# Two head attentions of a decoder: where the rows' maxima are subtracted from the scores

## The edit

VectorE subtracts: after its reduction it adds the negated maxima to the scores and writes the result to SBUF, in a new pair of buffers `less`, and ScalarE's exponential reads that. The matmuls of `less_maximum` are gone, the maxima are f32 instead of bf16, and the score banks are free for TensorE once VectorE has subtracted (`shifted`), no longer after the exponential (`prob_ready`).

```diff
-        negmax = [sb(f"negmax{j}", [P, H], BF16) for j in range(2)]
+        negmax = [sb(f"negmax{j}", [P, H]) for j in range(2)]
+        less = [sb(f"less{j}", [P, H * S]) for j in range(2)]
...
-        read_by = {"score": prob_ready, "q": q_ready, "k": k_ready, "qk": q_ready, "v": v_ready}
+        read_by = {"score": shifted, "q": q_ready, "k": k_ready, "qk": q_ready, "v": v_ready}
...
-                def less_maximum(G, u):
-                    pe.wait_ge(maxed, TILES * G + u + 1)
-                    buf = buffer("score", u)
-                    for m in range(2):
-                        high = negmax[u % 2][:, m * HP:(m + 1) * HP].unsqueeze(2).to_broadcast([P, HP, S])
-                        i = pe.matmul(buf[:, m, :], core.ident_b[:, :], high, start=False, stop=True, skip_group_check=True)
-                    i.then_inc(shifted, 1)
...
-                        if runs(G, u):
-                            less_maximum(G, u)
...
                             act.wait_ge(shifted, TILES * G + u + 1)
-                            act.activation(prob[u % 2][:, :], buffer("score", u).rearrange("p m c -> p (m c)"), ACT.Exp)\
-                               .then_inc(prob_ready, 1)
+                            act.activation(prob[u % 2][:, :], less[u % 2][:, :], ACT.Exp).then_inc(prob_ready, 1)
...
                             dve.tensor_reduce(negmax[u % 2][:, :], buffer("score", u).rearrange("p m (h k) -> p (m h) k", k=S),
                                               AX.X, ALU.max, negate=True).then_inc(maxed, 1)
+                            dve.wait_ge(maxed, TILES * G + u + 1)
+                            if again(G) or u > 1:
+                                dve.wait_ge(prob_ready, TILES * G + u - 1)
+                            dve.tensor_tensor(less[u % 2][:, :].rearrange("p (h k) -> p h k", k=S),
+                                              buffer("score", u).rearrange("p m (h k) -> p (m h) k", k=S),
+                                              negmax[u % 2][:, :].unsqueeze(2).to_broadcast([P, H, S]), ALU.add).then_inc(shifted, 1)
```

## What the kernel has to compute

```python
Q, K, V = heads(x @ wq + bq), heads(x @ wk + bk), heads(x @ wv + bv)   # 16 heads of 8
scores = einsum('bqhd,bkhd->bhqk', Q, K) / sqrt(8)     # rotary: Q, K turned by position
scores = where(mask == 0, -1e9, scores)
attn = softmax(scores, axis=-1)                        # exp(s - max(s)) / sum
out = einsum('bhqk,bkhd->bqhd', attn, V).reshape(b, 64, 128)
x = layer_norm(x + out @ wo + bo)
```

## Baseline

| what | value |
|---|---|
| median of 3 runs | 2306.05 us |
| profiled execution, its own time | 2301.89 us |
| its span in the profile | 2300.1 us |
| TensorE (PE) busy | 1831.1 us, 80% |
| VectorE (DVE) busy | 1256.0 us, 55% |
| ScalarE (ACT) busy | 982.1 us, 43% |
| mean granted TensorE clock | 0.886 of full speed |

### One profiled run, no edit

The page is one execution under the profiler, slowest core; times in us unless marked ns, Lnnn a source line. Parts: engine busy times, 40 slices in busy tenths (PEclk is TensorE's granted clock), DMA queues, the critical chain, the costliest instruction groups (busy, mean ns, idle before and its releaser), DMA issues. The chain is left out here.

```text
span 2300.1 us, 45113 instructions
## 1 busy us (share of the span) xinstructions
PE 1831.1 (80%) x15381; PEld 1364.0 (59%) x15381; DVE 1256.0 (55%) x3994; ACT 982.1 (43%) x1719; POOL 604.7 (26%) x652
## 2 busy tenths in 40 slices
PE   5999998799999699598833999999577588871930
PEld 3676776477777477476622999999544344431720
DVE  4666665466666589456642333333389445541137
ACT  2454554356556244355521222222277365551213
POOL 0000000000000011027772333333212036564732
PEclk9999999899999899788856999999888698985975
DMA  3111110211111111001113666666321143301235
GB/s 135 35 36 35 34 36 11 67 36 43 50 36 29 46 63 62 33 33 60 52 46 119 191 190 191 190 194 189 115 57 53 45 122 90 91 21 33 80 95 151
DMA packets 157282, 183.57 MB, mean 80 GB/s; under 512 B 59897, under 2 KB 90213, under 8 KB 156922
## 3 DMA queue, kind: packets, MB, share of 16 engines
q1 hardware_dynamic: 140028, 157.87, 23.6%
q0 software_dynamic: 14848, 20.19, 2.7%
q10 hardware_dynamic: 2304, 4.20, 0.5%
HBM read 112.70 MB, written 37.98 MB: 66 GB/s over the span
## 5 line engine op out<-in xcount | busy, mean ns | idle before, releaser
L2077 POOL DMA_INDIRECT first_out<-gated_y,gated_xs x144 | 139.8, 971 | 282.3 <-DVE gated_y L2181 258.2
L2170 DVE TENSOR_TENSOR gated_hT<-psum,gated_gate 128x512 f32<-128x512 f32 x144 | 99.7, 692 | 207.8 <-PE psum L2113 207.8
L1691 POOL DMA_INDIRECT second_in<-second_ticket,second_index x128 | 125.4, 980 | 103.4 <-DVE second_index L1677 63.2
L2113 PE MATMUL psum<-gated_xT,gated_wg 128*128 128x256 f32 x576 | 149.9, 383 | 1.5 <-DMA gated_wu<-in_e_wu 1.5
L2113 PE MATMUL psum<-gated_xT,gated_wu 128*128 128x256 f32 x576 | 148.7, 381 | 0.0
L2125 PEld LDWEIGHTS psum<-gated_wd,gated_hT 128*128 128x128 f32 x1152 | 139.9, 192 | 4.9 <-DVE gated_hT L2170 1.3
L1691 POOL DMA_INDIRECT first_in<-first_rows,first_index x128 | 126.0, 984 | 62.0 <-issue 37.9
L2125 PE MATMUL psum<-gated_wd,gated_hT 128*128 128x128 f32 x1152 | 140.3, 275 | 0.9 <-DVE gated_hT L2170 0.9
L2155 ACT ACTIVATE gated_gate<-psum 128x512 f32<-128x512 f32 x144 | 86.0, 597 | 124.8 <-PE psum L2113 124.8
L2113 PEld LDWEIGHTS psum<-gated_xT,gated_wu 128*128 128x128 f32 x576 | 110.2, 191 | 15.3
L259 POOL TENSOR_TENSOR rotary_norm_rstd<-rotary_norm_var,half 128x4 f32<-128x4 f32 x16 | 16.2, 1010 | 386.4 <-DVE rotary_norm_var L214 386.4
(11 more groups left out here) (419 smaller groups left out, 4458.6 us busy)
## 6 DMA issues: line engine op xcount, KB each, us to landing
gated_wg<-in_e_wg SPq DMA_DIRECT2D x72, 256.0 KB, 3.1
gated_wu<-in_e_wu SPq DMA_DIRECT2D x72, 256.0 KB, 3.5
gated_wd<-in_e_wd SPq DMA_DIRECT2D x72, 256.0 KB, 2.8
gated_xs<-first_in SPq DMA_DIRECT2D x72, 130.0 KB, 2.4
recurrence_picks_rows<-first_out SPq DMA_DIRECT2D x16, 512.0 KB, 4.0
returned<-context_zeros SPq DMA_DIRECT2D x16, 512.0 KB
last_rows<-returned SPq DMA_DIRECT2D x16, 512.0 KB, 4.3
strided_cT<-in_ctx_last SPq DMA_DIRECT2D x16, 320.0 KB, 3.3
```

The source lines that it names most:

```text
L1691: pool.indirect_dma_start(array, bass.IndirectOffsetOnAxis(ap=self.index[q][j][:, k, t:t + 1].bitcast(U32), axis=0), what, None, **bounds) ...
L2077: pool.indirect_dma_start(returned, bass.IndirectOffsetOnAxis(ap=xs[u][:, t, D:D + 1].bitcast(U32), axis=0), y[u % 2][:, t, :], None, boun ...
L2113: r = pe.matmul(bank[:, k * BLOCK:(k + 1) * BLOCK], w[:, col:col + P], xT[u % 2][:, :], start=True, stop=True, skip_group_check=True)
L2170: dve.tensor_tensor(hT[u % 2][:, 2 * m:2 * m + 2, :].rearrange("p k q -> p (k q)"), up_bank(m), gate[m][:, :], ALU.mult).then_inc(h_ready, 1)
```

## Timing with the edit

The kernel now needs 1.7% more time.

The changed kernel takes 2346.07 us (2343.76 to 2348.1) beside 2305.32 us for the kernel before on the same chip: a ratio of 1.0174, 95% interval 1.0156 to 1.0192, slower by 40.75 us.

A forecast was written before the change was run, and what follows sets the result against it. It took TensorE as the limit in both head attentions before, with late VectorE work costing more than the removed matmuls save: +11 us rotary and +22 us self, say 30 us, for 2336 us, range 2295 to 2360.

The forecast's parts named there:

- TensorE is the limit before: Both head attentions: TensorE busy about 90 of 90 us; if it stayed the limit, removing 128 pairs at 0.44 saves 56 us.
- The subtraction takes 1.25 us: VectorE, each tile: subtracting 1024 elements from PSUM takes 1.25 us, giving VectorE 5.05 us a tile against TensorE's 5.2.
- The harm arises in the fourth tile: Fourth tile of a group: TensorE's transposes of the next x wait for VectorE's scaled heads, about +2.0 us in a rotary tile.
- VectorE reaches the fourth tile's reduction 1.4 us after the scores: Fourth tile: reduction 1.4 us after the scores, heads 3.55 us later, so transposes come some 4.95 us after scores, not 2.8.
- +11 us in the rotary and +22 us in the self attention: Net loss over 16 groups in each attention: about +0.7 us a rotary group and +1.4 a self group, say 30 us.
- The earlier release of the score banks gains nothing: Score banks in both attentions: freeing them earlier gains nothing, since TensorE was not waiting for them.
- The strongest way to the other side: Both attentions: VectorE's idle waits and the buffers absorb the subtraction, TensorE stays the limit, 2250 us; chance of faster 0.17.

## Review

### Why the prediction came out as it did

The main cause, outright: in the third and fourth tile of every four-tile group VectorE has the layer norm and block diagonals to do besides the softmax, and the subtraction there makes it late for what TensorE needs next. TensorE then stands once a group, 49.7 us in all, and behind most of these stands it works for some us at a lower granted clock. With VectorE subtracting in the first two tiles of a group only, the kernel took 2278.72 us, 26 us faster than the kernel before; in the last two only, 2369.17 us, 64 us slower. The whole change, 40.75 us slower, is near their sum (38 us) in total, but by the traces not by stage: in the rotary attention the halves come to -15.6 and +15.8 us, where the whole change costs 13.3, and in the self attention to -12.9 and +47.5, where it costs 25.9.

The sum as measured, from kernel to kernel: removing TensorE's matmuls with nothing in their place took 36.0 us off (2269.3 us). The changed kernel with its stands filled with useless transposes, which held the granted clock at 1.00, took 2315.61 us, 46.3 us more than that: the price of the late VectorE at full clock. The changed kernel as it is, with the stands empty, took another 30.5 us: the price of the clock. -36.0 + 46.3 + 30.5 = 40.8. The 49.7 us of stands are no term beside the 36: without the matmuls TensorE already stood 12.0 us for the heads, though VectorE had no more to do than before, so that about 38 us of the stands (49.7 less 12.0, an estimate) are the late VectorE's.

Point by point:

- *TensorE is the limit before, so the pair of matmuls that adds the maxima is worth 0.44 us a tile, 56 us in all.* The limit was right: TensorE was busy for 89.7 of 90 us, and moving its transposes of x to a freer place in the kernel before changed nothing (2305.55 us). The size was wrong: 36 us, 0.28 a tile. The distance from the pair to the next instruction is not what the rest closes up by; without the pair TensorE stood 12.0 us for the heads, and in the rotary attention the following output projection rose from 274 to 326 ns a matmul, some 7 us in all (an estimate from these two).
- *The subtraction takes 1.25 us.* It takes 1.225.
- *The harm arises in the fourth tile, in front of the transposes of x, whose bank the heads occupy.* Right as the place where the changed kernel stands (20.3 us in the rotary and 29.4 us in the self attention, 14 stands each), too narrow as a cause: with those transposes moved behind the next scores the kernel still took 2332.49 us, and TensorE stood 44.2 us for block diagonals and subtractions instead.
- *VectorE reaches the fourth tile's reduction 1.4 us after the scores, and the transposes come 4.95 us after the scores instead of 2.8.* This step failed in size: in a rotary tile of the changed kernel the reduction starts 0.47 us after the scores (237.06 less 236.59) and the transposes 3.97 us (240.56 less 236.59). The lengthening is 1.2 us, not the 2.0 that was put in (4.95 less 2.8 is 2.15). In a self tile (transposes at 546.63) it is 1.21 and 4.72 us beside 2.74 before: 2.0 us, where 2.7 was put in, 1.4 net and three times 0.44. The two further passes of the norm, named as the reason for more there, run behind the heads in this tile, not ahead of them.
- *What the sum left out:* the granted clock. After a stand of 1.5 us it was 0.55 for the next 3.5 us, and the score matmuls took 2.08 instead of 1.14 us. The clock fell so in eight of 13 rotary groups and ten of 13 self groups. This term of some 30 us stood in no step.
- *+11 us in the rotary and +22 us in the self attention, 33 and rounded to 30 in all.* By the trace the self attention starts 13.3 us later and lasts 25.9 us longer, but these figures hold the clock. At full clock, with the stands filled, a rotary group took about 0.2 us more than before and a self group 0.5 to 0.6, in place of the 0.7 and 1.4 put in, and the whole kernel 10.3 us more instead of 30. The place and the sign were understood; that the total came out near is luck: a forgotten clock of 30 us stood in for a net loss put 20 us too high.
- *The earlier release of the score banks gains nothing.* Not tried by itself. Before, TensorE's matmuls had stood for the exponential for 2.7 us in the whole rotary attention, 3 times, so there was little to gain.
- *The strongest way to the other side, 2250 us by absorbing the subtraction.* Absorbing is real in the first two tiles of a group, where it gained 26 us, and only there. 2250 us was not reached even with no subtraction at all (2269.3 us).

### What to carry to other kernels

Ask of a shift of work between engines not only what each engine has per group, but what is queued on the receiving engine at each place of the group and who waits behind it; here the same subtraction on VectorE gained 26 us in two tiles of four and lost 64 us in the other two. A wait removed from one instruction can show up at the next one that needs something of the late work: here, with the transposes that stood first moved, TensorE stood 44.2 us elsewhere instead of 49.7. What a removed instruction is worth is not its distance to the next one, as it may have covered other waits (36 us instead of 56). A new stand on TensorE should be priced with the slower work that may follow it, which here cost 30.5 us behind 49.7 us of stands.

### What the runs showed of the hardware

In the changed kernel, stands of TensorE of 1.5 us (rotary) and some 2.2 us (self), once in 22 to 25 us, brought its mean granted clock from 1.00 to 0.94, with 0.55 in the 3.5 us behind one stand that was looked at. Useless transposes in the stands held it at 1.00 and made the kernel 30.5 us faster. The length of the stand alone does not settle it: in the same kernel five of 13 rotary groups kept 1.00, four of them behind stands of 1.45 to 1.53 us, as long as those of the groups that fell; and with the subtraction in the last two tiles of a group only, rotary stands of the same total (20.1 and 20.3 us, 14 each) left the granted clock at 0.98. What settles it stays open.
